# Token rows first, wo in pieces, channel sums on PE: reordering a fused S4D, attention and feed-forward kernel

## The chip, the cores and the metric

One Trainium2 chip, all 8 NeuronCores. Each core computes 2 of the 16 batch elements, with no exchange between cores. The metric is the device time in microseconds of the slowest core. The engines are PE (TensorE), ACT (ScalarE), DVE (VectorE), POOL (GpSimd) and SP, which here only issues DMAs.

## What is computed

```python
# 16 batches; x (16, 128, 64, 2), txt (16, 32, 1024)
h = s4d_kernel(log_dt, C=x, B, inv_A_real, A_imag)   # K[ch, head, l] = 2 Re sum_n Cc[n] exp(dtA[n] l)
h = concatenate([h, txt], axis=1)                    # 128 tokens + 32 texts = 160 rows of 1024
# attention: 32 heads of 32, 8 key/value heads, rope, causal softmax
xn = layernorm(h)
q, k, v = xn @ Wq, xn @ Wk, xn @ Wv
h = h + softmax(mask(rope(q) rope(k)^T / sqrt(32))) v @ Wo
# feed forward with sign weights and 8 routed scale vectors
xf = layernorm(h); routing = softmax(xf @ gate_w.T)
h = h + ((xf * (routing @ in_scale)) @ sign(weight).T) * (routing @ out_scale) + bias
```

All inputs and the output are float32.

## The kernel before

Per core 2 x 160 = 320 columns (rows of h) and 1024 = 8 x 128 channels in blocks of 128 partitions. Each engine has its own instruction list, written out by hand. Every dependency is a semaphore, so on one engine an instruction that waits holds all behind it.

**S4D stage.** 128 heads in 4 groups of 32 and 8 chunks of 16. PE forms angles (`angles`, in the order of `ANGLES`) and exponents, ACT rounds and takes sines, DVE takes fractions (`fractions`), POOL multiplies sines and amplitudes (`step_amplitudes`, `position_amplitudes`). For each group DVE's `channels(gr)` (L1262) writes `g` = real step amplitude x real channel factor (L1276) and `gt` = the imaginary ones (L1277), both 128x1024 float32. Their sum is made on DVE for groups 0 and 3 (L1280) and on POOL for groups 1 and 2 (`channel_sum`, L1116). There is one `gt`, so a group's products wait for the sum of the group before. PE's `kernels(q)` (L409) multiplies 16 heads' sums with the position amplitudes, each into its own 32-row strip of PSUM. ACT copies the result (`steps_copy`), PE turns it by channel (`turned`), ACT writes tokens of `h2` (`tokens`), and DVE sums them (`token_sums`) for the first mean.

**Products.** Weights are scaled by a power of two from their mean square (`gram` on PE, `square_sums`, `scales` on DVE; `total` is the matmul between). They are split into a float16 high and low half; a product is three float16 matmuls. PE makes `qk_product(4)` (keys), then 0 to 3 (queries, 8 heads each, L543), and `v_product(0..3)`. For wo, ACT scales `raw` in place (L966) and copies it to the high half (L968), and POOL subtracts for the low half (L1153), quarter by quarter.

**Rope and stacks.** `rope(n, j)` on DVE reads the product from PSUM, POOL's `rotate(n)` combines, ACT and POOL split into halves (`rope_hi`, `rope_lo`) in `rt`, which has two buffers: `rope_hi(n)` waits for the stack n-2. SP's `stack(n, j)` (L324) sends six DMAs into `qs` or `ks`, where a head's queries lie on 96 partitions (high, high, low). The four loads of wo, 1 MB each, are issued on the same SP queue between stack 0 and stack 1.

**Attention.** The softmax maximum of every query is first found from scores by query: PE's `maxima_scores(kv)` (L571) writes three banks (two of tokens, one of texts), DVE's `maxima(kv)` (L1427) reduces them. The text queries are first gathered into `qb` by DVE (`queries_of_texts`). `maxima_by_head(j)` transposes the maxima of two key/value heads, `maxima_split(j)` (L1434) makes float16 halves `mt`, and SP's `maxima_rows(j)` (L333) sends them, four DMAs, as rows 96 and 97 of `qs`. `scores(n)` then subtracts the maximum within the matmul. n runs over six groups, (half of the heads) x (tokens of batch 0, tokens of batch 1, texts). ACT's `probabilities(n)` takes the exps, `values(n)` multiplies with v, `inverses`, `normalised` (L1448), `attention_hi`, `attention_lo` finish. The three score banks go round in the order of the list `SCORES`, four others in the order of `USES`: who is later in the list waits until the one three (four) places earlier is read.

**After it.** `projection` (wo, waits for all `low_o`), residuals, the second norm, routing, `feed_forward`. wf is loaded into `raw` once wo's low halves are made.

The instruction order around the change, from the kernel:

```python
# SP:   stack(0,4); wait lo_q 4; load_o(0..3); stack(1,0); stack(2,1); stack(3,2); stack(4,3); maxima_rows(0..3)
# PE:   qk_product(4), (0..3); v_product(0), (1); gram(3); v_product(2); total(3); v_product(3);
#       maxima_scores(0), (1), (2); maxima_by_head(0); maxima_scores(3); maxima_by_head(1); scores(0); ...
# ACT:  rope_hi(0..4); v_copy(0); high_o(0), (1); v_copy(2); high_o(2), (3); probabilities(0); ...
```

## Time and profile before

| | |
|---|---|
| median of 3 runs | 272.74 us (272.47 to 273.12) |
| the profiled execution | 272.68 us |
| its span, slowest core (3) | 270.9 us |
| spans of the 8 cores | 268.9 to 270.9 us |
| busy: PE, DVE, ACT, POOL | 196.9, 187.2, 122.9, 103.7 us |

The page of the profile cuts the span into 40 slices of 6.77 us; a digit is the busy share in tenths, PEclk the granted clock in tenths of full:

```profile
PE   0298955364463529999999714898798999698795
DVE  3873999939787995873203987477336877787984
POOL 0588474767703000876206697001212520230100
PEclk9999996557555558999999975799799999999999
DMA  6989700000000000028994200000593000000022
```

The timeline lists instructions of one engine in order of time with what ended the idle time before them; a row with xN holds N instructions. PE's spans of single matmuls overlap, since they are pipelined.

### The profile page before, as it was taken

The numbers are of one execution on the slowest core, as the hardware profiler recorded it, in microseconds if no ns is written. First come the engines' busy times: TensorE is split into PE (matmuls) and PEld (weight loads), VectorE is DVE, ScalarE is ACT, GpSimd is POOL, SyncE is SP. The second block draws the span as 40 slices with busy tenths as digits, with TensorE's granted clock in tenths as the row PEclk, the third lists the DMA queues.
The fourth block names the chain that finished last, engine by engine and source line by source line (L and its number), as shares of the span: only waits on it lengthen the run. The fifth ranks groups of instructions, "written<-read, shape, count | busy, mean of one in ns | idle before, by whom it ended". The sixth has DMA issues, their size and how long they took to land.

```text
span 270.9 us, 4960 instructions; the slowest of 8 cores (268.9 to 270.9 us)
## 1 busy us (share of the span) xinstructions
PE 196.9 (73%) x2054; PEld 139.4 (51%) x2054; DVE 187.2 (69%) x300; ACT 122.9 (45%) x153; POOL 103.7 (38%) x100
## 2 busy tenths in 40 slices
PE   0298955364463529999999714898798999698795
PEld 0122752142352216777799501444336998685695
DVE  3873999939787995873203987477336877787984
ACT  1278735256834385021005993444874851052310
POOL 0588474767703000876206697001212520230100
PEclk9999996557555558999999975799799999999999
DMA  6989700000000000028994200000593000000022
GB/s 146 289 224 324 244 4 0 0 2 0 4 2 0 0 0 2 0 61 196 322 242 93 76 3 2 0 4 1 190 341 123 2 0 2 0 4 24 27 77 73
DMA packets 13373, 21.02 MB, mean 78 GB/s; under 512 B 3595, under 2 KB 12430, under 8 KB 12558
## 3 DMA queue, kind: packets, MB, share of 16 engines
q1 hardware_dynamic: 13350, 20.70, 26.8%
q8 instruction: 16, 0.26, 0.4%
q14 instruction: 7, 0.06, 0.1%
HBM read 16.88 MB, written 1.31 MB: 67 GB/s over the span
## 4 chain that ended last, share of the span: by engine, by line
PE 45%; DVE 34%; issue 7%; ACT 5%; POOL 4%; DMA 2%; SPq 1%; DVEq 0%; POOLq 0%; ACTq 0%
PE psum L531 4%; PE psum L532 4%; PE psum L533 4%; DVE gt L1277 3%; DVE prod L1360 2%; PE psum L707 2%; DVE mxa L1430 2%; PE psum L709 2%; PE psum L708 2%; DVE g L1276 2%; PE psum L406 2%; PE psum L764 2%; PE psum L763 2%; DVE qb L1425 1%; DVE lw L1258 1%
## 5 line engine op out<-in xcount | busy, mean ns | idle before, releaser
L531 PE MATMUL psum<-x,wqk 128*128 128x320 f16 x80 | 24.9, 311 | 7.5 <-DVE x L1392 7.5
L707 PE MATMUL psum<-x,wo 128*128 128x160 f16 x128 | 26.9, 233 | 1.3 <-DVEq L1465 1.3
L708 PE MATMUL psum<-x,wo 128*128 128x160 f16 x128 | 26.8, 233 | 0.0
L709 PE MATMUL psum<-x,wo 128*128 128x160 f16 x128 | 26.8, 233 | 0.0
L532 PE MATMUL psum<-x,wqk 128*128 128x320 f16 x80 | 24.9, 311 | 0.0
L533 PE MATMUL psum<-x,wqk 128*128 128x320 f16 x80 | 24.8, 310 | 0.0
L954 ACT ACTIVATE rt<-att 128x640 f16<-128x640 f32 x5 | 3.7, 737 | 37.6 <-POOL att L1144 21.4
L763 PE MATMUL psum<-x,wqk 128*128 128x160 f16 x128 | 18.4, 233 | 0.0
L764 PE MATMUL psum<-x,wqk 128*128 128x160 f16 x128 | 18.4, 233 | 0.0
L975 ACT ACTIVATE rawkv<-psum,fac 128x512 f32<-128x512 f32 x24 | 14.9, 688 | 7.4 <-PE psum L618 6.8
L1143 POOL TENSOR_TENSOR att<-prod 128x320 f32<-128x320 f32 x5 | 8.4, 1679 | 25.3 <-DVE prod L1419 25.3
L1153 POOL TENSOR_TENSOR wo<-raw,wo 128x2048 f16<-128x2048 f32 x4 | 16.2, 4068 | 3.4 <-ACT wo L968 3.4
L1114 POOL TENSOR_TENSOR wo<-lw,wo 128x1024 f32<-128x1024 f32 x5 | 14.2, 2846 | 7.5 <-ACT lw L852 7.5
L1157 POOL TENSOR_TENSOR x<-att,x 128x512 f16<-128x512 f32 (+1 forms) x4 | 4.1, 1036 | 31.2 <-ACT x L989 31.2
L442 PE MATMUL psum<-ident,xf 128*64 128x64 f32 x128 | 8.3, 308 | 9.3 <-ACT h L865 4.9
L1430 DVE TENSOR_REDUCE mxa<-psum 128x4 f32<-128x512 f32 x16 | 10.4, 683 | 6.7 <-PE psum L584 6.6
L531 PEld LDWEIGHTS psum<-x,wqk 128*128 128x128 f16 x80 | 8.1, 101 | 11.2 <-issue 7.8
L707 PEld LDWEIGHTS psum<-x,wo 128*128 128x128 f16 x128 | 12.6, 98 | 2.5 <-DVEq L1465 1.5
L442 PEld LDWEIGHTS psum<-ident,xf 128*64 128x64 f32 x128 | 7.1, 212 | 12.2 <-issue 12.2
L424 PE MATMUL psum<-wo,g 128*32 128x64 f32 x256 | 8.4, 314 | 6.3 <-issue 6.3
L1148 POOL TENSOR_TENSOR rt<-att,rt 128x640 f16<-128x640 f32 x5 | 7.0, 1400 | 15.5 <-ACT rt L954 15.5
L763 PEld LDWEIGHTS psum<-x,wqk 128*128 128x128 f16 x128 | 12.5, 98 | 0.6 <-issue 0.5
(257 smaller groups left out, 609.5 us busy)
## 6 DMA issues: line engine op xcount, KB each, us to landing
raw<-in_wq SPq DMA_DIRECT2D x1, 4096.0 KB, 19.0
raw<-in_wo SPq DMA_DIRECT2D x4, 1024.0 KB, 11.1
raw<-in_wf SPq DMA_DIRECT2D x1, 4096.0 KB, 17.6
qs<-rt SPq DMA_DIRECT2D x24, 80.0 KB, 5.7
out<-h SPq DMA_DIRECT2D x8, 160.0 KB, 2.0
rawkv<-in_wk SPq DMA_DIRECT2D x1, 1024.0 KB, 9.3
rawkv<-in_wv SPq DMA_DIRECT2D x1, 1024.0 KB, 11.9
grid<-in_grid SPq DMA_DIRECT2D x1, 840.0 KB
```

The source lines that it names most:

```text
L442: last = mm(by_channels[q][64 * odd:64 * odd + 64, 64 * n:64 * n + 64].rearrange("p (h n) -> p h n", h=4), steps[:, n, :], pick, start=Tru ...
L531: mm(out, w_hi(k), x[:, 0, k, :], start=(k == 0), stop=False)
L532: mm(out, w_hi(k), x[:, 1, k, :], start=False, stop=False)
L533: last = mm(out, w_lo(k), x[:, 0, k, :], start=False, stop=(k == KB - 1))
L707: mm(ps[:, 0:TB], wo[:, 0, k, c], x[:, 0, k, :], start=(k == 0), stop=False)
L708: mm(ps[:, 0:TB], wo[:, 0, k, c], x[:, 1, k, :], start=False, stop=False)
L709: last = mm(ps[:, 0:TB], wo[:, 1, k, c], x[:, 0, k, :], start=False, stop=(k == KB - 1))
L763: mm(ps[:, 0:TB], wf[:, k, c], x2[:, 0, k, CB[b]], start=(k == 0), stop=False)
L764: last = mm(ps[:, 0:TB], wf[:, k, c], x2[:, 1, k, CB[b]], start=False, stop=(k == KB - 1))
L975: A(pf[:, 4 * (n % 2) + g, :], ps, ACT.Exp, scale=fac[:, 0:1]).then_inc(score_free(f"S{n}{g}"), 1)
L1153: gp.tensor_tensor(wo[:, 1, k], raw[:, k, :], wo[:, 0, k], ALU.subtract).then_inc(lo_o, 1)
L1430: v.tensor_reduce(mxa[:, b, kv, :], ps.rearrange("p (h k) -> p h k", h=4), AX.X, ALU.max).then_inc(score_free(f"M{kv}{b}"), 1)
```

## The change

**S4D stage.** The channel sums are gone from DVE and POOL. `gt` has two buffers like `g`, and `kernels(q)` issues 32 matmuls instead of 16: four heads with `g`, the same four with `gt` accumulating on the same PSUM. Room for the second `gt` comes from placing some small tiles of the start (`wd`, `wt`, `cs`, `rec`, `ee`) inside `x1` and `prod`.

**Order.** SP issues one load of wo after each of the stacks 0 to 3. PE's `maxima_scores(0)` stands before `qk_product(3)`, (1) before the v products, (2) and (3) among them, `maxima_by_head(0)` and (1) too, and `maxima_scores(4)` and (5) are one place earlier; DVE's list and the bank orders follow. `maxima_split` finishes the tokens before it starts the texts, with a semaphore for each, and `maxima_rows` sends the token rows first. `scores` waits for the token rows in the token groups and for the text rows in the text groups.

**wo.** ACT writes the high half in one pass from `raw` with the scale. DVE makes the low half with one scalar_tensor_tensor, one quarter each after `maxima(4)`, `maxima_split(2)`, `maxima_split(3)` and `normalised(1)`.

```diff
-USES = ("mean0 mean1 var0 var1 qk4a qk4b qk0a qk0b qk1a qk1b qk2a qk2b qk3a qk3b v01 v23 maxT0 maxT1 maxT2 "
+USES = ("mean0 mean1 var0 var1 qk4a qk4b qk0a qk0b qk1a qk1b qk2a qk2b qk3a qk3b v01 maxT0 v23 maxT1 maxT2 "
...
-SCORES = [f"{use}{part}" for use in "M0 M1 M2 M3 S0 M4 S1 M5 M6 S2 M7 S3 S4 S5".split() for part in ("01t" if use[0] == "M" else "0123")]
+SCORES = [f"{use}{part}" for use in "M0 M1 M2 M3 M4 S0 M5 S1 M6 S2 M7 S3 S4 S5".split() for part in ("01t" if use[0] == "M" else "0123")]
...
-        gt = sb("gt", [P, GH, IH, CH])
+        gt = sb("gt", [P, 2, GH, IH, CH])
...
-                sp.wait_ge(mt_ready, j + 1)
                 hs = slice(8 * j, 8 * j + 8)
+                sp.wait_ge(mt_ready, 2 * j + 1)
                 for hl in range(2):
...
+                    sp.dma_start(tokens_of(qs[96 + hl:97 + hl, hs, :]), mt[:, hl, 0:256].rearrange("h (b q) -> h b q", b=CH)).then_inc(token_rows[j], 16)
+                sp.wait_ge(mt_ready, 2 * j + 2)
+                for hl in range(2):
+                    sp.dma_start(texts_of(qs[96 + hl:97 + hl, hs, :]), mt[0:2, hl, 256:512].rearrange("p (h b q) -> p h b q", h=4, b=CH)).then_inc(text_rows[j], 16)
 
             stack(0, 4)
             sp.wait_ge(lo_q, 4)
-            for n in range(KB // 2):
-                load_o(n)
+            load_o(0)
             stack(1, 0)
+            load_o(1)
             stack(2, 1)
+            load_o(2)
             stack(3, 2)
+            load_o(3)
             stack(4, 3)
...
-                    pe.wait_ge(sum_dve if gr in DVE_SUMS else sum_pool, (DVE_SUMS if gr in DVE_SUMS else POOL_SUMS).index(gr) + 1)
+                    pe.wait_ge(g_ready, gr + 1)
...
-                for h in range(LH):
...
+                for h0 in range(0, LH, 4):
+                    for part in (g, gt):
+                        for h in range(h0, h0 + 4):
+                            r = 32 * (h % 4)
+                            last = mm(by_steps[q % 2][r:r + 32, h // 4, :], part[:, gr % 2, LH * (q % 2) + h, :, :].rearrange("p i c -> p (i c)"),
+                                      ampL[:, LH * q + h, :], start=(part is g), stop=(part is gt))
...
-            for j in range(4):
+            for j in range(3):
                 qk_product(j)
-
+            maxima_scores(0)
+            qk_product(3)
+            maxima_scores(1)
             v_product(0)
+            maxima_scores(2)
             v_product(1)
+            maxima_by_head(0)
+            maxima_scores(3)
             pe.wait_ge(ld_o, 64)
             gram(3, raw[:, :, :], 0, 8)
             v_product(2)
+            maxima_by_head(1)
             total(3, 3, 1)
             v_product(3)
...
+            maxima_scores(4)
 
             pe.wait_ge(init, 2)
             scores(0)
-            maxima_scores(4)
+            maxima_scores(5)
             scores(1)
-            maxima_scores(5)
             maxima_by_head(2)
...
-                A(raw[:, k, :], raw[:, k, :], ACT.Copy, scale=scale[:, 3:4]).then_inc(scaled_o, 1)
-                act.wait_ge(scaled_o, n + 1)
-                A(wo[:, 0, k], raw[:, k, :], ACT.Copy).then_inc(hi_o, 1)
+                A(wo[:, 0, k], raw[:, k, :], ACT.Copy, scale=scale[:, 3:4]).then_inc(hi_o, 1)
...
+            def low_o(n):
+                k = slice(2 * n, 2 * n + 2)
+                dve.wait_ge(hi_o, n + 1)
+                v.scalar_tensor_tensor(wo[:, 1, k], raw[:, k, :], scale[:, 3:4], wo[:, 0, k], ALU.mult, ALU.subtract).then_inc(lo_o, 1)
+
             low_q(1)
             rope(0, 4)
...
             rope(3, 2)
+            queries_of_texts(0)
+            maxima(0)
             rope(4, 3)
+            queries_of_texts(1)
+            maxima(1)
+            queries_of_texts(2)
+            maxima(2)
+            maxima_split(0)
+            maxima(3)
+            queries_of_texts(3)
             square_sums(slice(3, 4), 3)
+            maxima_split(1)
             scales(2, slice(3, 4), WBITS)
...
             maxima(4)
+            low_o(0)
             maxima(5)
             maxima_split(2)
+            low_o(1)
             maxima(6)
             dve.wait_ge(rope_ready, QKB)
             normalised(0)
             maxima(7)
             maxima_split(3)
+            low_o(2)
             normalised(1)
+            low_o(3)
             normalised(2)
```

## Rows read from the trace of the kernel before

**Rows 1.** Core 3 in the list of cores: span, mean granted TensorE clock.
```profile
core 3: 270.9 us, clock 0.861
```

**Rows 2.** The page's shares of the chain that ended last, by engine.
```profile
PE 45%; DVE 34%; issue 7%; ACT 5%; POOL 4%; DMA 2%; SPq 1%; DVEq 0%; POOLq 0%; ACTq 0%
```

**Rows 3.** Timeline of PE, 58 to 80: start us, us, what, count.
```profile
58.26 1.08 PE L424 MATMUL psum<-wo,g 128*32 128x64 f32 x32
...
79.91 1.00 PE L519 MATMUL psum<-sums,avg 128*128 128x192 f32 x2 [1.08 <-DVE sums L1285]
```

**Rows 4.** Busy us of each engine in two stretches, clock, DMA share.
```profile
130.00:145.00 15.00, 15.00 (x162) 13.03 (x161) 2.35 (x6) 0.74 (x1) 2.89 (x3) 1.00 0.94 235
177.00:192.60 15.60, 12.69 (x147) 6.30 (x143) 12.63 (x23) 8.62 (x15) 2.31 (x2) 1.00 0.01 2
```

**Rows 5.** Timeline of POOL, 65 to 74.
```profile
65.08 2.36 POOL L1118 TENSOR_TENSOR g<-g,gt 128x1024 f32<-128x1024 f32 x1
...
70.08 3.15 POOL L1114 TENSOR_TENSOR wo<-prod,wo 128x1024 f32<-128x1024 f32 x1 [0.31 <-ACT prod L852]
```

**Rows 6.** DVE line 1277, the second channel product: ns min/median/max.
```profile
L1277 DVE TENSOR_TENSOR gt<-x,xfT x4: 1212/2287/3373, 39.8 to 70.9; 128x1024 f32<-128x1024 f32 x4
```

**Rows 7.** Timeline of ACT, 64 to 78.
```profile
64.26 1.05 ACT L833 ACTIVATE x<-x 128x1024 f32<-128x1024 f32 x1
...
77.86 0.38 ACT L865 ACTIVATE h<-psum 128x256 f32<-128x256 f32 x1 [0.66 <-PE psum L442]
```

**Rows 8.** Timeline of SP's queue: the four loads of wo.
```profile
121.37 3.50 SPq L322 DMA_DIRECT2D raw<-in_wo  x4
```

**Rows 9.** Timeline of POOL, 122 to 130.
```profile
122.04 1.40 POOL L1148 TENSOR_TENSOR rt<-att,rt 128x640 f16<-128x640 f32 x1 [0.85 <-ACT rt L954]
...
129.05 0.86 POOL L1143 TENSOR_TENSOR att<-prod 128x320 f32<-128x320 f32 x1 [1.73 <-DVE prod L1419]
```

**Rows 10.** SP's line 331, the stacks: issue ns, and us to landing.
```profile
L331 SPq DMA_DIRECT2D qs<-rt x24: 547/606/2812, 124.9 to 152.0; - x24
...
DMA to landing us min/median/max: 2.6/3.1/14.2
```

**Rows 11.** Timeline of DVE, 128 to 148.
```profile
128.08 0.49 DVE L1418 TENSOR_TENSOR prod<-psum,sinT 128x320 f32<-128x320 f32 x1 [2.02 <-PE psum L533]
...
147.09 1.20 DVE L1425 COPY qb<-qs 96x512 f16<-96x512 f16 x1
```

**Rows 12.** Timeline of PE: first and last matmul of maxima_scores(0).
```profile
148.69 0.38 PE L582 MATMUL psum<-bmask 128*128 128x512 bf16 x1
...
149.75 0.18 PE L592 MATMUL psum<-ks,qb 96*128 96x32 f16 x1
```

**Rows 13.** Timeline of DVE, 176 to 193.
```profile
176.98 0.74 DVE L1440 TENSOR_SCALAR mt<-psum 8x256 f16<-8x256 f32 x2 [0.78 <-PE psum L603]
...
192.12 0.42 DVE L1463 TENSOR_TENSOR att<-psum,att 128x256 f32<-128x256 f32 x1
```

**Rows 14.** Timeline of ACT, 147 to 194.
```profile
147.26 2.00 ACT L966 ACTIVATE raw<-raw,scale 128x2048 f32<-128x2048 f32 x1
...
163.33 1.40 ACT L975 ACTIVATE rawkv<-psum,fac 128x512 f32<-128x512 f32 x2
...
169.67 0.69 ACT L975 ACTIVATE rawkv<-psum,fac 128x512 f32<-128x512 f32 x1 [0.16 <-PE psum L618]
...
193.22 0.42 ACT L989 ACTIVATE x<-att 128x256 f16<-128x256 f32 x1
```

**Rows 15.** DVE line 1309, a low half of a weight quarter: ns min/median/max.
```profile
L1309 DVE SCALAR_TENSOR_TENSOR wqk<-raw,scale,wqk x4: 2340/2342/2950, 100.0 to 111.6; 128x2048 f16<-128x2048 f32 x4
```

**Rows 16.** Timeline of PE: the wait before 191.42.
```profile
191.42 0.39 PE L617 MATMUL psum<-bmask 128*128 128x512 bf16 x1 [2.60 <-DMA qs<-mt]
```

**Rows 17.** Busy time and clock (before the DMA share), core 3, 194 to 196.
```profile
194.00:196.00 2.00, 2.00 (x16) 0.81 (x17) 0.00 (x0) 1.95 (x4) 0.38 (x1) 0.50 1.12 344
```

**Rows 18.** The same of core 6.
```profile
194.00:196.00 2.00, 1.76 (x19) 0.74 (x21) 0.00 (x0) 1.91 (x4) 0.34 (x1) 1.00 0.81 303
```

More of the change, by code:

```diff
@@ L104, in fusion_kernel @@
         eo = sb("eo", [P, 65])
-        ee = sb("ee", [P, 3, 65])
+        ee = prod[:, :, :].rearrange("p n t -> p (n t)")[:, LH * JL:LH * JL + 195].rearrange("p (a n) -> p a n", a=3)
         ei = sb("ei", [P, 65], I32)
-        wd = sb("wd", [P, 2, MODES])
-        wt = sb("wt", [P, 2, MODES])
+        spare = x1[:, :, :, :].rearrange("p a k t -> p (a k t)").bitcast(F32)[:, 2048:2560].rearrange("p (s a n) -> p s a n", s=4, a=2)
+        wd, wt, cs, rec = (spare[:, n] for n in range(4))
         wabs = sb("wabs", [P, MODES])
-        cs = sb("cs", [P, 2, MODES])
-        rec = sb("rec", [P, 2, MODES])
         over = wt
@@ L207, in fusion_kernel @@
         sa_full, sa_free = ([sem(f"sa_{n}{b}") for b in range(3)] for n in ("full", "free"))
-        stacked, rows_loaded = [sem(f"stacked{n}") for n in range(QKB)], [sem(f"rows_loaded{j}") for j in range(4)]
+        stacked, token_rows, text_rows = [sem(f"stacked{n}") for n in range(QKB)], [sem(f"token_rows{j}") for j in range(4)], [sem(f"text_rows{j}") for j in range(4)]
         rot_ready, rot_hi, rope_ready, v_ready, qb_ready, mt_ready = (
@@ L611, in scores @@
                     if n in (0, 3) and g % 2 == 0:
-                        pe.wait_ge(rows_loaded[kv // 2], 64)
+                        pe.wait_ge(token_rows[kv // 2], 32)
+                    if part == 2 and g % 2 == 0:
+                        pe.wait_ge(text_rows[kv // 2], 32)
                     hs = slice(4 * kv, 4 * kv + 4)
@@ L667, in _ @@
             v_product(2)
+            maxima_by_head(1)
             total(3, 3, 1)
             v_product(3)
-            maxima_scores(0)
-            maxima_scores(1)
-            maxima_scores(2)
-            maxima_by_head(0)
-            maxima_scores(3)
-            maxima_by_head(1)
+            maxima_scores(4)
             pe.wait_ge(init, 2)
             scores(0)
-            maxima_scores(4)
+            maxima_scores(5)
             scores(1)
-            maxima_scores(5)
             maxima_by_head(2)
@@ L1114, in position_amplitudes @@
                 gp.tensor_tensor(amp, lw[q % 4], amp, ALU.mult).then_inc(low_ready, 1)
-            def channel_sum(gr):
-                pool.wait_ge(g_ready, gr + 1)
-                gp.tensor_tensor(g[:, gr % 2], g[:, gr % 2], gt[:, :, :, :], ALU.add).then_inc(sum_pool, 1)
             pool.wait_ge(exp_done, 2 + LCHUNKS)
@@ L1125, in _ @@
             position_amplitudes(4)
-            channel_sum(1)
             step_amplitudes(2)
@@ L1129, in _ @@
             position_amplitudes(6)
-            channel_sum(2)
             step_amplitudes(3)
@@ L1163, in _ @@
             rope_lo(4)
-            for n in range(KB // 2):
-                low_o(n)
             for n in range(4):
@@ L1276, in channels @@
                 v.tensor_tensor(g[:, s], s_r, x_r, ALU.mult)
[L1277 to L1280 removed]
+                v.tensor_tensor(gt[:, s], s_i, x_i, ALU.mult).then_inc(g_ready, 1)
             def token_sums(gr):
@@ L1292, in square_sums @@
                 area = (grams[cols.start] if count == 1 else psum[:, 5, 0:256]).rearrange("p (n c) -> p n c", n=count)
-                link(v.tensor_tensor(diag[:, 0:count, :], area, ident[:, :].unsqueeze(1).broadcast_to([P, count, P]), ALU.mult))
-                v.tensor_reduce(sq[:, cols], diag[:, 0:count, :], AX.X, ALU.add).then_inc(diag_ready, 1)
+                squares_ = product[:, 0:P].unsqueeze(1) if cols.start == 3 else diag[:, 0:count, :]
+                link(v.tensor_tensor(squares_, area, ident[:, :].unsqueeze(1).broadcast_to([P, count, P]), ALU.mult))
+                v.tensor_reduce(sq[:, cols], squares_, AX.X, ALU.add).then_inc(diag_ready, 1)
                 dve.wait_ge(diag_ready, n)
```

51 lines of the change are left out of this document (10 added, 41 removed).

## The prediction

> **What bounds the kernel now.** I read the spans of the cores first: core 3 is the slowest with 270.9 us [rows 1]; its execution took 272.68 us, so 1.8 us lie outside the span, and the execution is 0.06 us under the median of 272.74. Then the shares of the chain of waits [rows 2]: PE holds 45% of it and DVE 34%, so no engine bounds the whole. The kernel is a row of stages, and I read each from its timeline. The reader is to see four of them, all in the trace's own microseconds. (a) To 80, the S4D kernel: angles, sines, amplitudes and channel products pass between PE, ACT, POOL and DVE, the clock is mostly at the lower level, and the stage ends where the first mean can start on PE at 79.91 [rows 3]. (b) 80 to 100, the norm: a plain chain, untouched. (c) 100 to 149, the products with wq, wk, wv: PE is full, DVE nearly idle (15.00 and 2.35 us of the 15 us from 130) [rows 4]. (d) 149 to 208, attention: short pieces of work handed between DVE, PE, ACT and SP's DMAs, nobody full. After 208 come the wo and feed-forward products, untouched; what (a) to (d) gain or lose is passed on one for one.
>
> **Channel sums on PE (stage a).** Removed: on DVE the sums of groups 0 and 3, on POOL those of groups 1 and 2, 2.36 us each [rows 5]. A DVE sum has the size of the product before it; I take 1.2 us, the least of the four such products; two of the four took nearly 3.4 [rows 6]. Added: each of the eight `kernels(q)` issues 32 matmuls instead of 16, and one call took 1.08 us [rows 3]. No row shows a second product that accumulates on the same 32-column tile. Bounds for the surcharge of a call: 0.5 us (the clock at its upper level halves it) and 2.1 us (it does not overlap at all across the four column tiles); I take 1.0, the same again, since the instructions are the same and merely twice as many.
>
> What that does on the way to 79.91, step by step. DVE goes on 1.2 us earlier after group 0, but meets POOL's products earlier too; I carry 1.0. That 1.0 is eaten by `kernels(2)`, doubled, ahead of angles 10; `kernels(3)`, doubled, makes the last angles 0.9 late, so ACT's last step sines start at 65.2 instead of 64.26 [rows 7] and end at 66.3. POOL's `step_amplitudes(3)` waited for more than the sines: `channel_sum(2)` stood ahead of it until 67.44 [rows 5]. With that gone it runs 66.3 to 68.7, and DVE's group 3 starts at 68.7; its second product, which started at 70.9 [rows 6], does so at 69.9. It took 3.37 us [rows 6] because POOL's 3.15 us product [rows 5] ran beside it; 1.1 us earlier, and POOL's partner later (its sines wait behind doubled `kernels(4)`), it should come through in 1.2. With the last sum gone too, DVE is 3 to 4 us early by then. What is late next is ACT: its queue (last position sines, table load, high halves, step and token copies) is pushed back by the doubled `kernels(4)`, then freed of its wait for the last sum. I find `tokens(5)` at 76.9 instead of 77.86 [rows 7], the third token sum behind it, and the first mean at 78.3: **1.6 us gained**. With the surcharge at 0.5 it is 2.4, at 2.1 (three of the doubled calls stand on this path) it is 0.
>
> **Loads in pieces, scores among the products (stage c).** From here I write times as the old trace has them and add the 1.6 at the end. `load_o(0)` is issued at 121.37 in under 1 us (four took 3.50) [rows 8]. `stack(1, 0)`, behind the other three until now, can go when POOL has its low half at 123.44 [rows 9]. Six issues at 0.606 us end at 127.1, and a stack piece lands 2.6 us after its issue when nothing is ahead, up to 14.2 when wo is [rows 10]: **129.6** by the near end, and 12 us later by the far one. The one megabyte ahead of it is issued over a microsecond earlier and should be through by then, so I take the near end. DVE's copy for the text queries then starts, one that took 1.20 us beside a POOL step [rows 11]; POOL's `rotate(3)`, two passes of 0.86, runs 129.05 to 130.7 [rows 9], so I put it at 130.5. PE has finished `qk_product(2)` at 128.0, just before DVE's last read of it at 128.08 [rows 11]. So PE, which never waited here, now stands **2.5 us** in front of `maxima_scores(0)`; `qk_product(3)`, both v products and the rest are queued behind it.
>
> What PE does more before `total(3)`: four `maxima_scores` of 1.2 us (148.69 to 149.93 [rows 12]) and two `maxima_by_head` of 0.6 us, 6.0 us; with the wait, 8.5. The later waits I find covered: stack(2, 1) and (3, 2) land some 134 and 139, each behind its megabyte, PE needs them at 142 and later; the last piece of wo lands about 142 and the gram starts at 147.6. The scales of wo follow `maxima_split(1)` on DVE (1.6 us: two pairs, from 176.98 [rows 13]), so ACT starts `high_o` at 156.9 instead of 147.26 [rows 14].
>
> **wo's high and low halves.** ACT saves its first pass over wo, 1.99 us each [rows 14], four times; the second now starts from the raw weights and I give it the same 1.99. Four of them and a v copy end at 165.4. `probabilities(0)` is still queued behind. It began at 163.33 before, but half of it stood until the maxima rows had landed and ended at 170.4 (its last piece is at 169.67 [rows 14]). Now the rows of heads 8 to 15 are there at 157.7, sent right after the token half of `maxima_split(1)`. So `probabilities(0)` runs 165.4 to 167.9, 2.5 us better. PE has nothing to do from 160.5 to 165.9: three score banks are full and ACT has read none. It comes back at the lower level, as it did before, and hands `maxima_by_head(2)` to DVE at 172.4 instead of 176.98 [rows 13].
>
> From there DVE becomes the last. In the stretch 177 to 192.6 it was busy 12.63 us [rows 4]. It gets three low halves on top; a DVE low half of this size takes 2.34 us undisturbed, 2.95 beside POOL [rows 15], where nobody waited for POOL's. 12.63 less 1.0 for the pass that POOL held up, plus 7.0, plus 0.8 of idle, is 19.5: `normalised(2)` ends at 191.9 instead of 192.54 [rows 13]. All but 0.6 of a 4.6 us lead is spent. ACT's `attention_hi(2)`, which had been kept by its own exps until 193.22 [rows 14], then starts at 191.9, and with it the exps of group 4, the values behind them and the rest of the chain: **1.3 us gained**. By bounds: with the low halves at 2.95 and the lead at 3.6, a loss of 1.2 there, which ACT turns into 0.5; with PE's clock up in 166 to 172 and 193 to 196, a gain of 2.6. The load of wf waits for the last low half, which ends near 190, about where its issue stood; PE waits for all low halves only at 203.
>
> Sum: 272.7 - 1.6 - 1.3 = **269.8 us**.
>
> **The clock.** A PE gap of 2.60 us before 191.42 [rows 16] was followed on core 3 by 0.50 (1.2 GHz) from 194 to 196 [rows 17], and on core 6, with the same work, by 1.00 (2.4 GHz) [rows 18]. A stretch of 3.4 us at half speed costs 1.7 us where PE bounds, as it does in stage c. So the new wait can add 1.7, or nothing. I leave it out of the sum and in the range. The Trainium skill ("TensorE: Matmul & The Clock Gate", Part 1) says that the throttled clock is the default and that activity releases it, which speaks against a change that opens a gap in a full PE. By that rule taken strictly the result would be 271.5; the two cores' rows agree with it once and disagree once.
>
> **The rivals.**
> - *Both halves go well, 267.3.* The wait before `maxima_scores(0)` is 1 us (the copy slips ahead of POOL), the clock is up when attention resumes: 1.5 and 1.0 less. For it: core 6's row. Chance 0.17.
> - *DVE takes it all, 271.2.* The low halves are placed ahead of `normalised(1)` and `(2)`, which ACT and PE wait for; if they cost 2.95 or the lead is 1 us shorter, only stage a's 1.6 is left. For it: the 0.6 us margin. Chance 0.15.
> - *No change, 272.7.* The double matmuls cost 2 us a call and eat stage a's gain, and attention is a draw. Chance 0.08.
> - *Slower, 274.8: the rows arrive late.* PE's order now makes 6.5 us of `qk_product(3)` and all after it wait for six small DMAs that stand behind a megabyte. Every microsecond that `stack(1, 0)` lands after 129.6 is one on PE; it decides from 132.5, where both gains are used up, and at 134.6 the kernel is slower by 2.1. Against it: the queue is idle for over a microsecond before the stack; for it: the 14.2 us row, and 1.7 us of clock that come with a longer wait. The Trainium skill ("DMA: Bandwidth & Descriptors", Queues, rings and completion order) has each engine consume descriptors in ring order; that agrees with the 14.2. Chance 0.16.
>
> **How the numbers follow.** The forecast, 269.8 with its own range of 268.6 to 271.0, has 0.44. What a measurement of this kernel can tell from no change is about 0.2%, 0.55 us. Faster by more takes the forecast and the first two rivals: 0.76. Within: 0.08. Slower: 0.16. The range from 266.8 to 273.6 leaves out most of the slow case and the far end of the good one, under 2 in 10.
>
> **What would show it.** First mean on PE near 78.3; `kernels(q)` at about 2.1 us; a PE gap of 2 to 3 us before the first of the score matmuls, near 126 to 129; `high_o` as four ACT pieces starting near 155; a PE gap of 5 us after the first three scores; DVE without gaps from 171 to 190; POOL empty between rope and attention. Wrong if the gap before `maxima_scores(0)` is over 5 us, if the first mean does not move, or if `normalised(2)` ends later than 191.

## The result, and the profile after

The changed kernel takes **275.48 us** (median; 273.38 to 281.15) against 272.47 for the kernel before in the same session: ratio 1.0108, 95% interval 1.0086 to 1.0131. A second session gave 274.34 against 272.60, 1.0076 [1.0052, 1.0101]. So it is slower by about 1%, where 269.8 was forecast. In the first profile the cores 0 to 3 were disturbed late in the run, as in single runs that widen some ranges below and that the ratios leave out, so all rows of the changed kernel here come from the profile of the second session. Its cores, span and mean granted TensorE clock:

```profile
core 0: 272.2 us, clock 0.856
core 1: 269.7 us, clock 0.860
...
core 3: 271.5 us, clock 0.862
core 4: 268.7 us, clock 0.879
...
core 6: 268.6 us, clock 0.860
```

The eight cores now spread over 3.6 us; before they lay between 268.9 and 270.9. Core 0 is the slowest and sets the time. I read it against core 3 of before [rows 1], the slowest there, from front to back. First the two ends of stage a (timelines of PE, ACT, POOL and DVE of core 0; they answer to [rows 3, 5 to 7]):

```profile
62.01 1.06 ACT L837 ACTIVATE x<-x 128x1024 f32<-128x1024 f32 x1
...
65.70 1.21 DVE L1262 TENSOR_TENSOR g<-x,xfT 128x1024 f32<-128x1024 f32 x1
66.83 1.22 DVE L1263 TENSOR_TENSOR gt<-x,xfT 128x1024 f32<-128x1024 f32 x1
...
67.00 3.29 POOL L1116 TENSOR_TENSOR wo<-prod,wo 128x1024 f32<-128x1024 f32 x1 [1.48 <-ACT prod L856]
...
74.33 0.59 PE L521 MATMUL psum<-sums,avg 128*128 128x192 f32 x2 [2.02 <-DVE sums L1268]
```

The first mean starts at 74.33 instead of 79.91. The last step sines start 2.25 us earlier, and DVE's second product of group 3 takes 1.22 us instead of 3.37, because POOL's product now starts after it has begun. Next the wait that the new order opens in stage c (PE, then DVE, then SP's queue; [rows 8, 10, 11]):

```profile
127.24 0.58 PE L584 MATMUL psum<-bmask 128*128 128x512 bf16 x1 [4.84 <-DMA qs<-rt]
...
126.85 0.29 DVE L1409 COPY qb<-qs 96x512 f16<-96x512 f16 x1 [3.52 <-DMA qs<-rt]
...
115.81 0.59 SPq L319 DMA_DIRECT2D raw<-in_wo  x1
117.83 3.80 SPq L328 DMA_DIRECT2D qs<-rt  x6
```

The six issues of `stack(1, 0)` end at 121.6, and PE can start at 127.24, over 5 us later. On the eight cores this wait is 2.92 to 4.84 us. The profile's view of all 24 stack DMAs of `qs` gives their way from issue to landing:

```profile
DMA to landing us min/median/max: 2.7/5.4/7.9
```

Before, the median was 3.1 and the longest 14.2 [rows 10]. In the first stretches from the end of the wait on, PE's granted clock is low (busy time by stretch: PE, PE load, DVE, ACT, POOL, clock, DMA share, GB/s; core 0, then core 4, whose wait was 2.93):

```profile
127.20:131.00 3.80, 3.76 (x22) 2.49 (x23) 1.78 (x3) 0.45 (x1) 1.40 (x1) 0.50 1.11 221
131.00:135.00 4.00, 4.00 (x24) 2.51 (x22) 0.40 (x1) 0.00 (x0) 0.00 (x0) 0.74 1.06 276
```

```profile
125.20:129.00 3.80, 3.75 (x25) 2.37 (x26) 1.69 (x3) 0.57 (x1) 1.40 (x1) 0.64 1.15 235
129.00:133.00 4.00, 4.00 (x28) 2.79 (x27) 0.89 (x2) 0.00 (x0) 0.00 (x0) 0.92 0.99 303
```

Last the attention, core 0 (DVE; [rows 13]):

```profile
155.35 0.16 DVE L1285 TENSOR_SCALAR tot<-psum 128x1 f32<-128x1 f32 x1 [0.15 <-DVE mt L1424]
...
158.31 2.34 DVE L1456 SCALAR_TENSOR_TENSOR wo<-raw,scale,wo 128x2048 f16<-128x2048 f32 x1
166.92 0.69 DVE L1414 TENSOR_REDUCE mxa<-psum 128x4 f32<-128x512 f32 x1 [6.27 <-PE psum L586]
...
173.41 2.35 DVE L1456 SCALAR_TENSOR_TENSOR wo<-raw,scale,wo 128x2048 f16<-128x2048 f32 x1 [0.16 <-DVE mt L1424]
...
183.39 0.41 DVE L1423 TENSOR_SCALAR mt<-psum 8x256 f16<-8x256 f32 x1 [1.61 <-PE psum L605]
...
185.18 2.35 DVE L1456 SCALAR_TENSOR_TENSOR wo<-raw,scale,wo 128x2048 f16<-128x2048 f32 x1 [0.16 <-DVE mt L1424]
...
189.74 2.35 DVE L1456 SCALAR_TENSOR_TENSOR wo<-raw,scale,wo 128x2048 f16<-128x2048 f32 x1 [0.16 <-DVE att L1443]
...
193.43 0.42 DVE L1443 TENSOR_TENSOR att<-psum,att 128x256 f32<-128x256 f32 x1
200.25 0.69 DVE L1436 TENSOR_TENSOR att<-psum,att 128x512 f32<-128x512 f32 x1 [6.40 <-ACT att L987]
```

L1456 is `low_o`. One pass stands in front of a 6.27 us gap; the other three stand ahead of `maxima(6)`, `normalised(1)` and `normalised(2)`. The 6.40 us gap behind them is not new: it was 6.51 before. The rows of before that are needed beside these (DVE, core 3):

```profile
146.32 0.16 DVE L1301 TENSOR_SCALAR tot<-psum 128x1 f32<-128x1 f32 x1 [2.20 <-PE psum L457]
...
199.06 0.69 DVE L1456 TENSOR_TENSOR att<-psum,att 128x512 f32<-128x512 f32 x1 [6.51 <-ACT att L985]
...
209.05 0.69 DVE L1471 TENSOR_TENSOR x<-att,x 128x512 f16<-128x512 f32 x1 [0.69 <-ACT x L989]
```

The first is DVE's read of `total(3)`, the last the attention's last low half, which ends at 209.7 before and at 210.9 after. From these rows the sum of the forecast can be set beside what happened (us):

| stretch | before, core 3 | changed, core 0 | difference | forecast |
|---|---|---|---|---|
| start to first mean | 79.9 | 74.3 | -5.6 | -1.6 |
| to `total(3)` read by DVE | 66.4 | 81.0 | +14.6 | +9.6 |
| to end of `normalised(2)` | 46.2 | 38.5 | -7.7 | -10.2 |
| to the attention's last low half | 17.2 | 17.1 | -0.1 | -0.7 |
| to the end | 61.2 | 61.3 | +0.1 | 0 |
| span | 270.9 | 272.2 | +1.3 | -2.9 |

Forecast for the second and third stretch: `high_o` at 156.9 instead of 147.26, and `normalised(2)` at 191.9 instead of 192.54. Those two came out worse by 5.0 and 2.5 us, the first better by 4.0.

The table compares the slowest cores, and part of its first two rows is the choice of cores: 0.8 of the 5.6 us is there before the first changed instruction (DVE's first channel product starts at 36.56 on core 0, and at 37.35 on core 3 before). In the means of the eight cores the stretches differ by -4.1, +12.2 and -8.0 us, and the spans are 270.3 and 269.9. So the average core lost 0.4 us, and most of what the slowest core lost, 1.3, comes from the spread.

### The profile page after: what moved, and what is told of

It reads as the page before. It is cut to its first block, busy times and chain, and to the rows that moved or that the text cites. A ratio compares the mean times of both kernels' runs of the same rounds, so it can differ in the third digit from the quotient of the medians.

```text
span 279.3 us, 5467 instructions; the slowest of 8 cores (265.7 to 279.3 us)
## 1 busy us (share of the span) xinstructions
PE 206.3 (74%) x2310; PEld 149.3 (53%) x2310; DVE 186.3 (67%) x302; ACT 115.3 (41%) x149; POOL 83.3 (30%) x94
## 4 chain that ended last, share of the span: by engine, by line
PE 45%; DVE 26%; ACT 9%; issue 9%; POOL 5%; DMA 3%; SPq 1%; DVEq 0%; ACTq 0%; POOLq 0%
PE psum L711 3%; PE psum L713 3%; PE psum L712 3%; PE psum L768 3%; PE psum L767 3%; DMA qs<-rt 2%; ACT wo L970 2%; PE psum L533 2%; PE psum L406 2%; PE psum L534 2%; POOL att L1139 2%; PE psum L535 2%; PE psum L426 2%; DVE g L1262 2%; DVE gt L1263 2%
## 5 line engine op out<-in xcount | busy, mean ns | idle before, releaser
L533 PE MATMUL psum<-x,wqk 128*128 128x320 f16 x80 | 25.8, 322 | 7.5 <-DVE x L1376 7.5
L711 PE MATMUL psum<-x,wo 128*128 128x160 f16 x128 | 30.1, 249 | 1.3 <-DVEq L1445 1.3
L713 PE MATMUL psum<-x,wo 128*128 128x160 f16 x128 | 30.1, 249 | 0.0
L712 PE MATMUL psum<-x,wo 128*128 128x160 f16 x128 | 30.1, 249 | 0.0
L534 PE MATMUL psum<-x,wqk 128*128 128x320 f16 x80 | 25.8, 323 | 0.0
L535 PE MATMUL psum<-x,wqk 128*128 128x320 f16 x80 | 25.8, 322 | 0.0
L1148 POOL TENSOR_TENSOR x<-att,x 128x512 f16<-128x512 f32 (+1 forms) x4 | 5.8, 1442 | 55.5 <-ACT x L991 55.5
L767 PE MATMUL psum<-x,wqk 128*128 128x160 f16 x128 | 21.7, 256 | 0.0
L768 PE MATMUL psum<-x,wqk 128*128 128x160 f16 x128 | 21.7, 256 | 0.0
L958 ACT ACTIVATE rt<-att 128x640 f16<-128x640 f32 x5 | 3.7, 737 | 38.7 <-POOL att L1140 31.3
L1414 DVE TENSOR_REDUCE mxa<-psum 128x4 f32<-128x512 f32 x16 | 10.6, 686 | 10.2 <-PE psum L586 10.1
L621 PE MATMUL psum<-bmask 128*128 128x512 bf16 x16 | 7.2, 449 | 10.7 <-ACT rawkv L977 9.8
L711 PEld LDWEIGHTS psum<-x,wo 128*128 128x128 f16 x128 | 13.5, 106 | 2.5 <-DVEq L1445 1.5
L533 PEld LDWEIGHTS psum<-x,wqk 128*128 128x128 f16 x80 | 8.5, 106 | 11.6 <-issue 7.8
L767 PEld LDWEIGHTS psum<-x,wqk 128*128 128x128 f16 x128 | 13.9, 108 | 0.7 <-issue 0.7
L768 PEld LDWEIGHTS psum<-x,wqk 128*128 128x128 f16 x128 | 13.9, 109 | 0.1
L712 PEld LDWEIGHTS psum<-x,wo 128*128 128x128 f16 x128 | 13.4, 105 | 0.1
L713 PEld LDWEIGHTS psum<-x,wo 128*128 128x128 f16 x128 | 13.5, 105 | 0.0
L444 PE MATMUL psum<-ident,xf 128*64 128x64 f32 x128 | 6.1, 250 | 8.9 <-ACT h L869 5.0
```

Of the source, the lines that this page charges most:

```text
L533: mm(out, w_hi(k), x[:, 0, k, :], start=(k == 0), stop=False)
L534: mm(out, w_hi(k), x[:, 1, k, :], start=False, stop=False)
L535: last = mm(out, w_lo(k), x[:, 0, k, :], start=False, stop=(k == KB - 1))
L711: mm(ps[:, 0:TB], wo[:, 0, k, c], x[:, 0, k, :], start=(k == 0), stop=False)
L712: mm(ps[:, 0:TB], wo[:, 0, k, c], x[:, 1, k, :], start=False, stop=False)
L713: last = mm(ps[:, 0:TB], wo[:, 1, k, c], x[:, 0, k, :], start=False, stop=(k == KB - 1))
```

## The parts of the change, one at a time

**Channel sums on PE, alone.** Kernel before plus this part of the diff:

```diff
-                        last = mm(..., g[...], ..., start=True, stop=True)
+                    for part in (g, gt):
+                        last = mm(..., part[...], ..., start=(part is g), stop=(part is gt))
```

> The kernel before with the channel sums on PE alone; order, loads and wo as before. Theory: the S4D stage is a gain in itself and nothing after it takes it back. The first mean comes 3.7 us earlier (as it does in the changed kernel, 75.1 instead of 79.2 on the mean of the cores), and the end follows: about 268.8 against 272.5 before. Rival: the gain is lost later, because the cores no longer run in step or the clock falls in other places; then 271 to 272.5 with the first mean early all the same.

Measured: 268.37 (267.69 to 269.82), ratio 0.9856 [0.9815, 0.9897]. A gain of 4.3 us, not 1.6, and it is passed on in full: the first mean starts at 72.5 to 76.2 on the eight cores, against 78.5 to 79.9.

**Token rows first, on top of the sums.**

```diff
-                        pe.wait_ge(rows_loaded[kv // 2], 64)
+                        pe.wait_ge(token_rows[kv // 2], 32)
+                    if part == 2 and g % 2 == 0:
+                        pe.wait_ge(text_rows[kv // 2], 32)
```

> The kernel before with the channel sums on PE, and the token halves of the maxima finished and sent first. Theory: PE's two waits for these rows (3.75 us before 167.75 and 2.60 before 191.42 in the kernel before) each shrink by 0.75 us on DVE and 1.35 us of issues; with ACT and DVE behind, 1 to 2 us of it reach the end: 267 against 268.4. Rival: ACT's four high halves and DVE's chain set the pace and nothing is gained, 268.4.

Measured: **266.42** (266.13 to 266.63), 0.9774 [0.9748, 0.9800], 2.0 less than the sums alone. The wait of 2.60 us for the rows of the maxima [rows 16] is 0.73 here (PE, core 3; 0.67 to 0.73 on the eight cores):

```profile
183.19 0.39 PE L620 MATMUL psum<-bmask 128*128 128x512 bf16 x1 [0.73 <-DMA qs<-mt]
```

**wo's halves, on top of the sums:** ScalarE in one pass, VectorE's low halves at the places of the changed kernel.

```diff
-                A(raw[:, k, :], raw[:, k, :], ACT.Copy, scale=scale[:, 3:4]).then_inc(scaled_o, 1)
-                act.wait_ge(scaled_o, n + 1)
-                A(wo[:, 0, k], raw[:, k, :], ACT.Copy).then_inc(hi_o, 1)
+                A(wo[:, 0, k], raw[:, k, :], ACT.Copy, scale=scale[:, 3:4]).then_inc(hi_o, 1)
```

> The kernel before with the channel sums on PE, wo's high half in one ACT pass and its low half on DVE at the changed kernel's places. Theory: the low halves ahead of maxima(6), normalised(1) and normalised(2) cost 2.35 us each on the chain, and ACT's 8 us saved are mostly waited away for the maxima rows: 271 against 268.4. Rival: without POOL's 16 us beside it DVE's copies for the text queries fall from 3.7 to 0.3 us, twice, and ACT is early; then it is a gain, 266.

Measured: 273.51 (272.67 to 288.82), 1.0040 [1.0025, 1.0055]: 5.1 us worse than without. From the end of `normalised(0)` to that of `normalised(1)` it is 10.3 us, as in the changed kernel (10.2), against 6.8 before.

**Sums, rows and halves together,** which is all of the change but the order of loads and scores.

> The changed kernel without the new order: sums on PE, token rows first, wo's halves on ACT and DVE, but loads, scores, products and maxima in the order of the kernel before. Theory: the order is what makes the changed kernel slow (PE waits for a full DMA queue, by another amount on each core, and the slowest counts); without it 268 to 270, and the spans of the eight cores lie within 3 us of each other instead of 8. Rival: the low halves on DVE are the greater loss; then it stays above 272.

Measured: 269.79 (269.65 to 270.20), 0.9904 [0.9881, 0.9926]: 3.4 above sums and rows. Taking POOL off wo does help DVE; the copies of the text queries, 3.27 us and more beside POOL's passes, take 0.29 without them (DVE, core 4, first the kernel with POOL's low halves, then this one):

```profile
150.69 3.27 DVE L1416 COPY qb<-qs 96x512 f16<-96x512 f16 x1 [0.21 <-DVE mt L1431]
158.60 3.71 DVE L1416 COPY diag<-qs 96x512 f16<-96x512 f16 x1 [0.21 <-DVE mt L1431]
```

```profile
150.87 0.29 DVE L1407 COPY qb<-qs 96x512 f16<-96x512 f16 x1 [0.21 <-DVE mt L1422]
155.80 0.29 DVE L1407 COPY diag<-qs 96x512 f16<-96x512 f16 x1 [0.21 <-DVE mt L1422]
```

The Trainium skill ("SBUF — State Buffer", Who interferes with whom) says that VectorE in a two-port mode and GpSimd contend for a shared port pair, and that whoever issues first has it for the whole instruction while the other is blocked. These copies agree: the first ends at 153.96, where POOL's second pass ends too (153.81). But what the copies lost was less than what four passes at 2.35 us cost on DVE at those places.

**The loads in pieces, on top of the sums,** scores in the order of before.

```diff
-            for n in range(KB // 2):
-                load_o(n)
-            stack(1, 0)
-            ...
+            load_o(0)
+            stack(1, 0)
+            load_o(1)
+            ...
```

> The kernel before with the channel sums on PE and wo's four loads issued one behind each of the stacks 0 to 3; the scores stand where they stood. Theory: the DMA queue is full from about 117 to 142 us, so what goes to the stacks is taken from wo; the last megabyte now lands behind the fourth stack and PE's gram of wo, which never waited, waits 1 to 4 us, by another amount on each core: about 270.5 against 268.4 with the sums alone. Rival: the gram's wait is covered by the v products and the time stays at 268.4.

Measured: 281.42 (280.75 to 288.07), 1.0353 [1.0286, 1.0419]. The mechanism was the expected one, its size was not: 13 us, where 2 were expected. The gram waits 6.8 to 10.9 us on the eight cores (SP's queue, then PE, core 1):

```profile
131.54 3.71 SPq L329 DMA_DIRECT2D qs<-rt  x6
135.29 0.58 SPq L320 DMA_DIRECT2D raw<-in_wo  x1
```

```profile
146.92 4.34 PE L454 MATMUL psum<-raw 128*128 128x128 bf16 x39 [10.92 <-DMA raw<-in_wo]
```

The last piece of wo is now queued behind `stack(3, 2)`, which waits for POOL's low half; it is issued at 135.29, and the gram (L454), which waits for it, starts 11.6 us later. In the changed kernel, whose scores fill PE in the meantime, the gram does not wait. The reverse is the changed kernel with the four loads in front.

```diff
-            load_o(0)
-            stack(1, 0)
-            load_o(1)
-            ...
+            for n in range(KB // 2):
+                load_o(n)
+            stack(1, 0)
+            ...
```

> The changed kernel with all four loads of wo ahead of stack(1, 0), as in the kernel before. Theory (the stacked rows of head group 1 stand in the queue behind the weights): the four megabytes ahead of the stack add about 9 us to the wait of maxima_scores(0), which becomes 12 to 14 us on every core, the gram then waits for nothing, and the clock falls once for longer: 281 to 285. Rival (what costs is that the queue carries stacks and loads together, in whatever order): 274 to 277 as the changed kernel.

Measured: 284.64 (284.21 to 285.03), 9 to 10 us above the changed kernel. The ratio to the kernel before, 1.0281 [1.0248, 1.0314], is too small: in that session the kernel before took 276.92, with 274 us on its cores 4 to 7 and 269.6 on 0 to 3, while this kernel's cores 0 to 3 and 4 to 7 take the same, 280.5 and 280.4. The wait before `maxima_scores(0)` is 13.55 us on core 0 and 8.9 to 13.5 on the others, and the gram waits for nothing:

```profile
137.89 0.59 PE L582 MATMUL psum<-bmask 128*128 128x512 bf16 x1 [13.55 <-DMA qs<-rt]
```

So four megabytes ahead of the stack make this wait about 9 us longer than one does. The Trainium skill ("DMA: Bandwidth & Descriptors", Queues, rings and completion order) has each SDMA engine consume descriptors in ring order, and this row agrees. Loads and scores have to move together, and even so a wait is left.

## Where the wait goes, and where the low halves stand

Three kernels start from the changed one. **Scores of head group 1 behind `qk_product(3)`** (and DVE's copy and maxima behind `rope(4, 3)`), so that the rows have time to land:

```diff
-            maxima_scores(0)
             qk_product(3)
+            maxima_scores(0)
```

> The changed kernel, but maxima_scores(0) stands behind qk_product(3) on PE, and its copy and maxima behind rope(4, 3) on DVE. Theory: the wait of 2.1 to 5.5 us in front of maxima_scores(0) is what the slowest core loses; with it gone PE reaches total(3) 3 to 5 us earlier and the kernel takes about 272 against 275.4 for the changed one. Rival: DVE's low halves decide behind it anyway, the earlier start of ACT's high halves is waited away, and the time stays at 275.

Measured: 275.51 (273.83 to 277.37), 1.0113 [1.0052, 1.0174]: nothing gained. The wait moved on. On core 7, the slowest with 275.4 us (the others 265.4 to 269.6), the gram waits for the last piece of wo and then runs at the lower clock; on core 0 its wait was 0.26:

```profile
147.14 6.27 PE L454 MATMUL psum<-raw 128*128 128x128 bf16 x64 [2.84 <-DMA raw<-in_wo]
```

Core 2 waited 2.81, kept the upper clock (the same 64 matmuls in 3.84 us) and took 269.6, so the wait alone is not what makes core 7 late.

**Low halves 1 to 3 behind `normalised(2)`.**

```diff
-            low_o(1)
             maxima(6)
             ...
-            low_o(2)
             normalised(1)
-            low_o(3)
             normalised(2)
+            low_o(1)
+            low_o(2)
+            low_o(3)
```

> The changed kernel, but DVE makes the low halves 1, 2 and 3 of wo behind normalised(2), in its idle time of about 7 us, instead of one ahead of maxima(6) and two ahead of normalised(1) and (2). Theory: these three passes of 2.35 us stand in the chain; the normalised groups come 5 to 7 us earlier and the end 3 to 5, about 271.5 against 275.4. Rival: PE's and ACT's waits set the pace and DVE only fills them; then 275 again, or worse, as the load of wf then starts 8 us later.

Measured: 275.70 (274.17 to 284.43), 1.0097 [1.0063, 1.0132]. The attention ends at 199.4 to 206.5 on the eight cores instead of 207.5 to 210.9, but the end follows by 63 to 68 us instead of 61.2. wf goes into the place of wo's raw weights; its load waits for the last low half, and ACT for the load (core 3):

```profile
215.15 7.03 ACT L1023 ACTIVATE wqk<-raw 128x8192 f16<-128x8192 f32 x1 [9.36 <-DMA raw<-in_wf]
```

**Both** together:

> Both edits of the two runs above in one kernel. Theory: the two losses lie one behind the other on the same chain and add up; 275.4 less 3.4 less 3.9, about 268. Rival: one hides the other; then no better than the better one of the two, 271 to 272.

Measured: 274.78 (271.59 to 277.78), 1.0030 [0.9994, 1.0066]: no difference from the kernel before can be told, and by the ratios it is 1 to 2 us under the changed kernel, where 7 were expected. The late load of wf is there again: the attention ends at 198.2 to 204.0, ACT waits 5.1 to 9.4 us for wf, and the end follows by 63 to 69 us.

So the passes should come neither ahead of what others wait for nor late. Two kernels put them into gaps. First on the order of before (sums, rows, halves in other places):

```diff
             queries_of_texts(3)
+            low_o(0)
             maxima(4)
-            low_o(0)
+            low_o(1)
             maxima(5)
             maxima_split(2)
-            low_o(1)
             ...
             maxima(7)
+            low_o(2)
             maxima_split(3)
-            low_o(2)
             normalised(1)
-            low_o(3)
             normalised(2)
+            low_o(3)
```

> The kernel before with channel sums on PE and token rows first (266.4 when run alone), plus wo in one pass on ScalarE and its low halves on VectorE, but these placed where VectorE waits for others: the first behind the last query-text copy, the second behind maxima(4), the third behind maxima(7), the fourth behind normalised(2). Theory (the low halves cost what they push, not what they last): with the changed kernel's places the same edit gave 269.8; two of its passes of 2.35 us stood ahead of normalised(1) and normalised(2). Here one stands ahead of normalised(1) and none ahead of normalised(2), so 264.5 to 266.5. Rival (the fourth of VectorE's passes is simply too much work, wherever it stands): 269 to 270.

Measured: 270.65 (270.07 to 270.76) in the session in which the kernel before took 276.92; 0.9771 [0.9738, 0.9804]. In this profile the cores 4 to 7 ran the full PE stretch of the products at a clock of 0.85 to 0.86, and their spans are 4 us above those of the cores 0 to 3 in the mean of the four runs. Neither the time nor the ratio can be set beside other sessions, but the cores 0 to 3 can. Their slowest takes 264.1 us in the mean of the runs, against 263.9 with sums and rows alone and 267.7 with the same parts and the low halves at the change's places. Placement takes back the 3.4 us; a gain beyond them is not shown. The fourth pass, behind `normalised(2)`, again makes ACT wait for wf, 1.2 to 6.0 us.

Then in the changed kernel. DVE's 6.27 us gap after the first pass takes two more:

```diff
             maxima(4)
             low_o(0)
+            low_o(1)
+            low_o(2)
             maxima(5)
             maxima_split(2)
-            low_o(1)
             maxima(6)
             ...
-            low_o(2)
             normalised(1)
-            low_o(3)
             normalised(2)
+            low_o(3)
```

> The changed kernel with the low halves of wo 0, 1 and 2 all behind maxima(4), where VectorE had a gap of 6.3 us before the next maxima, and the fourth behind normalised(2). Theory (three passes ahead of maxima(6), normalised(1) and normalised(2) cost some 4 us, and the load of wf starts no later than in the changed kernel): 271 to 272. Rival (the time is set by the wait for the rows and by the clock on the slowest core alone, and VectorE's order is hidden behind ScalarE): 275.

Measured: 268.08 (267.09 to 268.93), again in the session in which the kernel before took 276.92, so its ratio of 0.9682 says too much. That is better than either theory had it. The next four runs set it beside the changed kernel, beside sums and rows, and beside a variant with the fourth low half early too, all in one session. The variant:

```diff
             maxima(5)
+            low_o(3)
             maxima_split(2)
             ...
             normalised(2)
-            low_o(3)
```

> The changed kernel as it is, as the common base of this group. Expected: 274 to 276, and against the run below with the low halves moved: 7 us slower if their place explains the loss (both theories of the last run put the rest on the rows and the clock).

> The changed kernel with low halves 0 to 2 behind maxima(4) and the fourth behind normalised(2), again. Theory (the place of the low halves is the main loss): 268 as before, 6 to 7 us under the changed kernel on this chip. Rival (the 268.1 came from the chip of that run, whose clock behaved otherwise): 271 to 273, that is 2 to 4 us under the changed kernel.

> The changed kernel with low halves 0 to 2 behind maxima(4) and the fourth behind maxima(5), where VectorE waited 2.7 us more. The load of wf is then issued near 172 instead of 190, and the end follows the attention by 61.2 us again instead of 63.3: 265.5 to 267, 2 us under the run above. Rival (the end was not held by wf, or the fourth pass delays the third maxima split by its whole 2.35 us): 268 to 270.

> Channel sums on PE and token rows first, nothing else of the change, again, beside the others on one chip. Theory: the order and wo parts, with low halves well placed, gain nothing over this one: 266.4, within 1 us of the run above. Rival (scores among the products are a gain once the low halves are out of the way): this one is 2 us or more slower than the run above.

| kernel | us, median (range) | ratio to before (272.60) |
|---|---|---|
| the changed kernel | 274.34 (273.99 to 275.19) | 1.0076 [1.0052, 1.0101] |
| low halves 0 to 2 early | 267.65 (267.14 to 268.97) | 0.9834 [0.9799, 0.9868] |
| all four early | 266.60 (266.01 to 269.07) | 0.9805 [0.9750, 0.9860] |
| sums and rows alone | 266.53 (266.12 to 283.60) | 0.9775 [0.9752, 0.9798] |

**Moving three DVE passes gains 6.7 us.** Core 0 of this profile is almost a twin of core 0 of the changed kernel up to `total(3)` (waits before the scores 4.68 and 4.84, `total(3)` at 155.04 and 155.35), so the rows can be laid side by side (DVE):

```profile
157.99 6.87 DVE L1456 SCALAR_TENSOR_TENSOR wo<-raw,scale,wo 128x2048 f16<-128x2048 f32 x3
166.60 0.69 DVE L1414 TENSOR_REDUCE mxa<-psum 128x4 f32<-128x512 f32 x1 [1.74 <-PE psum L586]
...
182.29 0.69 DVE L1436 TENSOR_TENSOR att<-psum,att 128x512 f32<-128x512 f32 x1 [0.24 <-DVE mt L1424]
...
186.64 0.42 DVE L1443 TENSOR_TENSOR att<-psum,att 128x256 f32<-128x256 f32 x1
187.22 2.35 DVE L1456 SCALAR_TENSOR_TENSOR wo<-raw,scale,wo 128x2048 f16<-128x2048 f32 x1 [0.16 <-DVE att L1443]
193.41 0.69 DVE L1436 TENSOR_TENSOR att<-psum,att 128x512 f32<-128x512 f32 x1 [3.83 <-ACT att L987]
```

Three passes, 6.87 us, end before `maxima(5)`, which starts no later than in the changed kernel (166.60 and 166.92). `normalised(2)` ends at 187.06 instead of 193.85: 6.8 us, all of the difference between the two times. The span follows the attention by 61.1 us here (204.1 to 265.2), so ACT's wait for wf, 3.19 us, does not reach the end; on core 4, as slow with 265.3, it is 5.93 and the end follows by 62.8. With the fourth pass early too nobody waits for wf, but the interval of the ratio overlaps that of the three: a gain in time is not shown. This variant has all four passes ahead of `normalised(2)`, as the changed kernel has, and so is the clean comparison: from `total(3)` to the end of `normalised(2)` it takes 31.3 to 32.0 us on the eight cores, the changed kernel 37.6 to 38.5. The place of the passes is all that differs. Nor was wf's load issued near 172 as expected. SP's queue has the last rows of the maxima ahead of it:

```profile
181.59 0.40 SPq L354 DMA_DIRECT2D raw<-in_wf  x1
```

With the low halves well placed, the new order and the one-pass halves come to the same time as sums and rows alone (266.60 and 266.53). Both take about 2% less than the kernel before and 2.8% less than the changed kernel.

## Why the prediction was wrong, point by point

**Stage a: right in sign, mis-sized, 1.6 forecast, 4.3 measured.** I carried the double matmuls at 1.0 us a call, twice ahead of angles. At the lower clock the surcharge was that: a call of 32 took 1.08 [rows 3], the doubled one begins at 42.40 and has its last eight at 43.89 for 0.44, 1.93 us. But in the later calls PE was at its upper clock and the doubled call ran from 58.63 to 59.72, 1.09 us, the same as the single one before (PE, core 0):

```profile
42.40 0.44 PE L426 MATMUL psum<-wo,g 128*32 128x64 f32 x8
...
43.89 0.44 PE L426 MATMUL psum<-wo,gt 128*32 128x64 f32 x8
...
58.63 0.32 PE L426 MATMUL psum<-wo,g 128*32 128x64 f32 x8
...
59.43 0.29 PE L426 MATMUL psum<-wo,gt 128*32 128x64 f32 x8
```

In the stretch from 56 to 62 the granted clock was 0.83 with 150 matmuls, and 0.50 with 98 before; with the sums alone it was 0.66 to 0.96 on the eight cores, and 0.50 to 0.65 before. The angles came earlier, not later: last step sines at 62.01 where I had 65.2, DVE's group 3 at 65.70 where I had 68.7. I had priced an added matmul at the clock of before. That DVE comes out ahead was right. The 1.22 us product was not the lever that I took it for: on the cores 2, 4, 5 and 7 it still took 3.4 us, and their first mean starts at 74.5 to 75.6, no later than on the others (74.0 to 76.3).

**The wait before `maxima_scores(0)`: the step that failed first.** "The one megabyte ahead of it is issued over a microsecond earlier and should be through by then, so I take the near end." It was not through: over 5 us from the last issue to PE's start, not 2.6, and a wait of 4.84 us on the slowest core (2.92 on the core with the shortest), not 2.5. Behind it came the clock, which I had left out of the sum: at 0.50 for 3.8 us and 0.74 for 4, PE lost 3.8 x 0.50 + 4 x 0.26 = 2.9 us on core 0; on core 4, at 0.64 and 0.92, 1.7 us. 2.3 us more wait and 2.9 of clock make 5.2; the stretch to `total(3)` missed by 5.0. The clock was low behind the gap on both cores, 0.50 and 0.64. The rule of the Trainium skill weighed in the prediction ("TensorE: Matmul & The Clock Gate", Part 1), that the throttled clock is the default and activity releases it, agrees with these rows. The rival "the rows arrive late" named this mechanism and asked for a landing 2.9 us after 129.6; the wait was 2.3 us longer than forecast, which in that reckoning was not enough without the clock. Its number, 274.8, lies near the measured time by luck, since it had neither the larger gain in stage a nor the loss in the attention. That the later waits are covered held in the changed kernel: the gram does not wait there.

**The halves of wo: right in mechanism, wrong in size, 2.5 us.** `high_o` as four single passes from 155.98, `probabilities(0)` from 164.28, PE's gap (5.87 us before 165.00) and the hand-over of `maxima_by_head(2)` to DVE, at 171.62, are about as forecast. The failed step is "12.63 less 1.0 ... plus 7.0, plus 0.8 of idle", 19.5 us from that hand-over to the end of `normalised(2)`. It took 22.2 (171.62 to 193.85): DVE was busy for 19.2 us where the sum has 18.6, and idle for 3.0 where it has 0.8. The longest idle time is 1.61 us before `maxima_split(3)`, where DVE waits for PE; with the passes in the gap it is 1.13. My reading is that the pass ahead of `maxima(6)` also holds up PE, whose result then comes back later; the other gaps were not taken apart. `normalised(2)` came 38.5 us after `total(3)` and not 35.9, and at 193.85 it is past the 191 that the prediction gave as a sign of being wrong. The rival "DVE takes it all" (271.2) saw this, but as a price of each pass or a shorter lead; the passes took 2.35 us each, as said. What decided was where they stood: with all four passes in gaps the same stretch took 31.3 to 32.0 us, about 4 better than forecast.

**The sum.** Forecast -2.9 us, measured +1.3 on the spans: 4.0 better in stage a, 5.0 worse in c, 2.5 worse at the head of d, and the 0.7 of d's rest was not got. The slower case that I gave 0.16 is the one that came, with two causes of which I had named one. With the place of the low halves set right the same kernel takes 267.65: without that loss even the late rows would have left a gain of 4.9 us.

**What stays open.** Why the wait differs from core to core (2.92 to 4.84 us in one profile) and which stack piece lands last was not taken apart. That the wait and the clock behind it cost what the table says is read from rows; no run took the wait away without opening another. That the doubled matmuls raise the clock of stage a is what the two stretches show together, not an isolated cause.

## What to carry to other kernels

A pass that is moved to an engine "with room" costs by what stands behind it, not by its length: with two passes of 2.35 us moved into a gap and a third behind the last product that others wait for, the kernel took 6.7 us less, and three moved too late delayed the load that reuses their input. Look for the engine's longest gap after the pass's input is ready, and for the DMA that waits for its end. And where a full PE gets a wait in its middle, count the wait of the slowest core and the low clock behind it; together they were 7.7 us here against 2.5 forecast.

## What the runs showed of the hardware that was not expected

- With one megabyte issued ahead of each of the stacks 1 to 4, their small copies landed after 5.4 us in the median (2.7 to 7.9), against 3.1 (2.6 to 14.2) where all four had been issued ahead of the first. `stack(1, 0)` started to be issued 2.0 us after its megabyte, and that was not enough.
- A doubled `kernels(q)` call costs 0.85 us more than a single one at the lower clock; at the upper clock it takes what the single one took at the lower (1.09 and 1.08).
- Splitting four loads between other copies delayed the last of them: it was issued at 130.7 to 135.3 on the eight cores, where with the sums alone all four were out by 115.4 to 121.5. The queue stood at the copies' waits; the gram then stood for up to 10.92 us.
- A full PE does not always have its upper clock. In one session core 4 was granted 0.86 from 115 to 145, with no gap before it, and core 1 went back to 1.00; `total(3)` came at 145.4 to 147.0 on the cores 4 to 7, and at 141.7 to 143.4 on 0 to 3 (low halves in gaps, order of before; core 4, then core 1, from 130 to 145):

```profile
130.00:145.00 15.00, 15.00 (x151) 12.94 (x150) 1.47 (x4) 1.96 (x3) 4.44 (x4) 0.86 0.58 115
...
130.00:145.00 15.00, 15.00 (x171) 13.67 (x170) 2.71 (x12) 4.45 (x5) 4.46 (x4) 1.00 0.63 125
```
